# Split rings of six pairs, filled four ahead, in layer 1 of a two-layer graph network

## The chip, the cores and the metric

One core of a Trainium2 chip. The time is device microseconds of one execution; lower is better. The kernel is written by hand, with explicit semaphores on every engine: TensorE (PE in the profile) multiplies, VectorE (DVE), ScalarE (ACT) and GpSimd (POOL) compute or issue transfers, SyncE (SP) issues transfers and relays semaphores.

## The reference

6250 nodes of 512 values and 100,000 edges, sorted by destination. The destinations are 6250 u^2 for uniform u, so nodes of low number have many edges and nodes of high number few.

```python
deg = maximum(segment_sum(ones, dst), 1)
h = relu(layernorm(x))
x = x + L0(h)          # attention over 8 heads: project, scores, softmax by dst, weighted sum of h[src]
h = relu(layernorm(x))
m = segment_sum(h[src], dst) / deg
y = h @ W_self.T + m @ W_neigh.T + bias
x = x + layernorm(y) * gamma + beta
```

All of it is float32. The change concerns the last four lines, called layer 1.

## The kernel before

**Tiles and pairs.** The nodes are 49 tiles of 128. The edges are 784 tiles of 128, taken as 392 pairs. A pair is 256 gathered rows of 512 values, side by side in 1024 columns (`GW`) of 128 partitions. `bounds` gives for each node tile `lo` and `hi`, the first and last pair that have edges of it. A pair on the border is used by both tiles: as the last of the one and as the first (`first1`) of the next. The pairs `lo+1` to `hi` are called the rest pairs of a tile here; each pair but the first of all is a rest pair of one tile only. Tile 0 has 56 rest pairs, tile 4 has 13, tiles 18 to 24 six, the last ones four.

**Layer 1, per pair.** GpSimd gathers the pair with two indirect transfers into one of the eight slots of `g_ring` (L648). SyncE waits until both have landed and counts `in1` (L571). ScalarE copies the pair to float32r, `hi_r` (`split`, L825), and puts the indices of the pair eight later into `idx_ring`. VectorE subtracts, `lo_r = g_ring - hi_r` (`new_pair1`, L1673), which frees the slot of `g_ring`. VectorE also makes the two one-hot matrices of the pair's edges (`hot_rest`, L1610), one buffer for each half. TensorE adds four products of 512 columns to the tile's bank: one-hot times `hi_r` and times `lo_r`, for each half (`step1`, L1105).

`hi_r` and `lo_r` are rings of three slots (`WORK`). ScalarE may overwrite a slot after these waits, and it fills one pair ahead of the one that the tile is at:

```python
def slot_free(eng, firsts, u, done_f, done_b):
    wait(eng, done_f, firsts)
    wait(eng, done_b, u)
...
rest_of(act, lo, hi, lambda u: new_pair1(d, u + 1))      # ScalarE, per rest pair u
```

TensorE counts `done_b1` up by one at the end of each rest pair; it starts at 3 (`WORK`). VectorE's order for rest pair u is: wait `done_a1 >= u`, one-hot of the first half; wait `done_b1 >= u + 2`, one-hot of the second half; wait for `hi_r` of the next pair, subtract. All engines run their instructions in the order written.

**Layer 1, per tile.** In `tile1` of TensorE (L1144) the dense work of earlier tiles stands between the pairs: after the first pair the bias and the tile's own rows times `W_self` (`own1`, L1124: a float32 product of one row of ones with the bias row, then four float32 products of 512 columns), after the second and third pair the mean of the neighbours times `W_neigh` (L1134), then eight transposes, and then the other rest pairs. ScalarE and VectorE do the moments, the scaling and the stores of earlier tiles between the pairs too (`between1`, L869 and L1692). The weights of layer 1 lie in `scan`, which layer 0 uses until its last transposes; SyncE loads them after it has relayed the last gather of layer 0 (L565).

Of the kernel before, what the change touches and what calls it, by code (L numbers as in the profile page):

```python
# [13 lines left out]
F32 = mybir.dt.float32  # L14
F32R = mybir.dt.float32r
BF16 = mybir.dt.bfloat16
I32 = mybir.dt.int32
I16 = mybir.dt.int16
ALU = mybir.AluOpType
ACT = mybir.ActivationFunctionType  # L20
AX = mybir.AxisListType

N_NODES, N_EDGES, DIM, HEADS = 6250, 100000, 512, 8
HEAD_DIM = DIM // HEADS
P = 128
KC = DIM // P
# [3 lines left out]
TILES = -(-N_EDGES // (P * CHUNKS)) * CHUNKS  # L30
TPC = TILES // CHUNKS
CHUNK = TPC * P
PAIRS = TILES // 2
# [10 lines left out]
EPS = 1e-5  # L44
SLOPE = 0.2
RING = 8
WEIGHED, WORK = 5, 3
ACT_HEADS = 4
AHEAD = 2
GW = 2 * DIM  # L50
EW = HEADS + 1
COUNT_STEPS, PLACE_STEPS = 8, 17
# [9 lines left out]
def wait(eng, sem, value):  # L62

    if not (isinstance(value, int) and value <= 0):
        eng.wait_ge(sem, value)


def ring(buf, u, depth, width):

    return buf[:, bass.ds((u % depth) * width, width)]  # L70


def gnn_kernel(nc, x, src, dst, dist, w0t, b0, att_src, att_dst, wst, wnt, bias, gamma, beta, out):
# [17 lines left out]
    with ctx:  # L91
        def sb(name, shape, dt=F32):
            return ctx.enter_context(nc.sbuf_tensor(name, shape, dt))
# [15 lines left out]
        row_as = sb("row_as", [P, DIM])  # L109
        row_ad = sb("row_ad", [P, DIM])  # L110

        src_e = sb("src_e", [P, TILES + 2 * (RING + 1)], I32)
        src_g = sb("src_g", [P, TILES], I32)
        dst_e = sb("dst_e", [P, TILES])
        same = sb("same", [P, CHUNK + 1], BF16)
# [40 lines left out]
        cont = sb("cont", [1, P])  # L156
# [11 lines left out]
            pass  # L168
        with nc.sbuf_tensor("msg", [P, WEIGHED * GW], F32) as msg:
            pass  # L170
        hi_r = sb("hi_r", [P, WORK * GW], F32R)
        lo_r = sb("lo_r", [P, WORK * GW], F32R)
        mT = [sb(f"mT{k}", [P, DIM]) for k in range(2)]
        yo = [sb(f"yo{k}", [P, DIM]) for k in range(2)]
        g_ring = sb("g_ring", [P, RING * GW])
# [2 lines left out]


        below = hn[0][0:64, 0:PAIRS]  # L180
        src_c = ex_buf[0:ROWS, 0:ROW_EDGES].bitcast(I32)
        dst_c = ex_buf[0:ROWS, ROW_EDGES:2 * ROW_EDGES].bitcast(I32)
        src_cf = ex_buf[0:ROWS, 2 * ROW_EDGES:3 * ROW_EDGES]
# [33 lines left out]
        es_m, ed_r = (ms[k][:, 0:n * HEADS] for k, n in ((0, 2 * BLOCKS), (1, NT)))  # L217
        iota_i, node_i = (md[1][:, a * P:a * P + n].bitcast(I32) for a, n in ((0, P), (1, NT + 1)))
        row_bias, row_gamma, row_beta = (scan[:, (2 * KC + q) * DIM:(2 * KC + q + 1) * DIM] for q in range(3))
        ones_r = cont[:, :]  # L220
        ex3 = ex_buf[:, :].rearrange("p (t h) -> p t h", h=EW)


# [110 lines left out]
        def rest_of(eng, lo, hi, body):  # L334

            with eng.If(lo < hi):
                with eng.Fori(lo + 1, hi + 1) as u:
                    body(u)
                eng.nop()
            eng.nop()  # L340

        def second_then_rest(eng, lo, hi, second, between, body, after=None, end=None, last=None):


            second_pair = nc.s_assert_within(lo + 1, 1, LAST_PAIR, skip_runtime_bounds_check_because="lo < hi")

            def if_second(step):
                with eng.If(lo < hi):
                    step()
                    eng.nop()  # L350
                eng.nop()

            if_second(lambda: second(second_pair))
            between()
            if after:
                if_second(lambda: after(second_pair))
            with eng.If(lo + 1 < hi):
                with eng.Fori(lo + 2, hi + 1) as u:
                    body(u)
                eng.nop()  # L360
            eng.nop()
            if end:
                end()
            if last:
                if_second(lambda: last(hi))
# [34 lines left out]
            eng.wait_ge(done_f, d)  # L400
            eng.wait_ge(done_b, lo + WORK)

        def slot_free(eng, firsts, u, done_f, done_b):

            wait(eng, done_f, firsts)
            wait(eng, done_b, u)

        def load_row(eng, row, of, signal):
            eng.dma_start(row[:, :], of.rearrange("(a n) -> a n", a=1).to_broadcast([P, DIM])).then_inc(signal, 16)

# [2 lines left out]
        def _(sp):  # L413
# [142 lines left out]
            move(TPC - 1, 0, TPC // 2)  # L556


            with sp.Fori(0, PAIRS // RING) as i:
                for k in range(RING):  # L560
                    sp.wait_ge(g_in[k], 32 * (i + 1))
                    sp.sem_inc(in0, 1)  # L562
            sp.sem_inc(in0, AHEAD - 1)

            sp.dma_start(ws.rearrange("p (k n) -> p k n", k=KC),  # L565
                         wst.rearrange("(k p) n -> p k n", p=P)).then_inc(s_w1, 16)
            sp.dma_start(wn.rearrange("p (k n) -> p k n", k=KC),
# [2 lines left out]
                load_row(sp, row, of, s_w1)  # L570
            with sp.Fori(0, PAIRS // RING) as i:  # L571
                for k in range(RING):
                    sp.wait_ge(g_in[k], 32 * (i + 1) + 32 * (PAIRS // RING))
                    sp.sem_inc(in1, 1)


        @block.gpsimd
# [98 lines left out]
        def _(act):  # L676
# [148 lines left out]
            def split(u):  # L825

                act.wait_ge(in1, u + 1)
                act.activation(ring(hi_r, u, WORK, GW), ring(g_ring, u, RING, GW), ACT.Copy).then_inc(hi1, 1)  # L828
                stage(u + RING, idx1)

            def new_pair1(d, u):
                slot_free(act, d + 1, u, done_f1, done_b1)
                split(u)

            def transposed1(d, k):
# [49 lines left out]
            def tile1(d, k):  # L885
                lo, hi = bounds(act, d)
                between1(d, k, lo)
                rest_of(act, lo, hi, lambda u: new_pair1(d, u + 1))

            load_h1(0, 0)  # L890
            load_h1(1, 1)
            for u in range(2):
                split(u)
            node_tiles(act, tile1, 6)
            for d in range(NT, NT + 4):
# [8 lines left out]
        def _(pe):  # L904
# [180 lines left out]
            node_tiles(pe, tile0, 4)  # L1085


            pe.wait_ge(m_one, 1)
            pe.sem_inc(done_a1, 1)
            pe.sem_inc(done_b1, WORK)  # L1090
            pe.wait_ge(s_w1, 80)

            def add1(k, one_hot, u, t, start):
                for part in (hi_r, lo_r):
                    last = mm(ps[k][:, :], one_hot[:, :], part[:, bass.ds((u % WORK) * GW + t * DIM, DIM)],  # L1095
                              start=start and part is hi_r, stop=True, skip_group_check=True)
                return last

# [25 lines left out]
            def own1(d, k):  # L1124

                pe.wait_ge(m_hT, d + 1)
                wait(pe, n_yn, d - 1)
                mm(ps[6 + k][:, :], ones_r, row_bias[0:1, :], start=True, stop=False)  # L1128
                for c in range(KC):
                    last = mm(ps[6 + k][:, :], hT[k][:, c * P:(c + 1) * P], ws[:, c * DIM:(c + 1) * DIM],  # L1130
                              start=False, stop=False)
                last.then_inc(m_self, 1)
# [50 lines left out]
        def _(dve):  # L1183
# [489 lines left out]
            def new_pair1(u):  # L1673

                dve.wait_ge(hi1, u + 1)
                tt(ring(lo_r, u, WORK, GW), ring(g_ring, u, RING, GW), ring(hi_r, u, WORK, GW).bitcast(F32),  # L1676
                   ALU.subtract).then_inc(lo1, 1)

            def moments1(d, k):
# [20 lines left out]
            def tile1(d, k):  # L1700
                lo, hi = bounds(dve, d)

                def hots(u):
                    hot_rest(u, k, ohr_rest, hot_a1, hot_b1, done_a1, done_b1)

                def body(u):
                    hots(u)
                    new_pair1(u + 1)
                def between():
                    between1(d, k)  # L1710
                    if in_tiles(d + 1):
                        if from_tile(d, 1):
                            tile_done(dve, d, lo, done_f1, done_b1)
                        new_numbers(d + 1, 1 - k)
                        hot_first(1, d + 1, hi, 1 - k, ohr_first, hot_f1, done_f1)
                second_then_rest(dve, lo, hi, hots, between, body, after=lambda u: new_pair1(u + 1))

            dve.memset(ones_r, 1.0).then_inc(m_one, 1)
            for u in range(2):
                new_pair1(u)  # L1720
            new_numbers(0, 0)
            hot_first(1, 0, 0, 0, ohr_first, hot_f1, done_f1)
# [25 lines left out]
```

## Time and profile before

| | us |
|---|---|
| median of three runs (lowest, highest) | 3310.05 (3306.38, 3316.54) |
| the profiled execution | 3318.13 |
| its span, first to last instruction | 3316.3 |
| preparation, node projection, edge terms, softmax weights | 0 to 881 |
| layer 0, pairs | 881 to 1970 |
| layer 1 | 1978 to 3317 |

The trace is one execution. Stages were read from the timeline. A matmul's duration in the rows overlaps that of the next one, so the distance of two starts tells what one costs. A float32 product of 512 columns appears as two instructions.

### The profile page before, as it was taken

Reading aid. Unit: us, or ns where it says so; the run is one execution under the profiler, and the core shown is the slowest. Engines: PE = TensorE matmul, PEld = TensorE weight load, DVE = VectorE, ACT = ScalarE, POOL = GpSimd, SP = SyncE. Lnnn points to the kernel's source line nnn. Section 1 sums busy time; section 2 is a strip of 40 time slices with the busy share of each in tenths; the row PEclk is TensorE's granted clock in tenths of the full one; section 3 lists DMA queues with packets and bytes.
Section 4 is the critical chain, followed back from the end, with each engine's and each line's share of the span. In section 5 each row is a group of like instructions: output and inputs, shape, how many; then the busy total and the mean of one; then the engine's idle time right before and its main releaser. Section 6 shows DMA issues by size and latency. Waiting matters only on the chain.

```text
span 3316.3 us, 69830 instructions
## 1 busy us (share of the span) xinstructions
PE 2734.7 (82%) x11615; PEld 1538.8 (46%) x11616; DVE 2160.7 (65%) x4390; ACT 1319.3 (40%) x3738; POOL 2308.8 (70%) x2074
## 2 busy tenths in 40 slices
PE   6887999871499999999999966677788888888997
PEld 2434776550255555555555433334444444444443
DVE  7786665454766666666666765556667777666665
ACT  2330000001345555555666653334444454444443
POOL 3556777775477777777777648887878877766561
PEclk9997998775699999999999985557788999989898
DMA  4553443320367777777777766566666677656552
GB/s 116 136 148 91 118 120 95 77 47 6 111 197 203 214 216 221 229 230 233 239 240 231 228 217 172 170 172 180 187 203 200 201 213 218 201 177 191 165 176 90
DMA packets 237136, 570.23 MB, mean 172 GB/s; under 512 B 69163, under 2 KB 69164, under 8 KB 236970
## 3 DMA queue, kind: packets, MB, share of 16 engines
q0 software_dynamic: 137984, 412.77, 44.4%
q10 hardware_dynamic: 65538, 132.16, 12.1%
q1 hardware_dynamic: 33576, 24.88, 2.7%
q8 instruction: 12, 0.20, 0.0%
q14 instruction: 26, 0.21, 0.0%
HBM read 515.71 MB, written 52.54 MB: 171 GB/s over the span
## 4 chain that ended last, share of the span: by engine, by line
PE 40%; issue 19%; POOL 13%; DVE 11%; DMA 9%; DVEq 3%; ACT 2%; ACTq 1%; POOLq 0%; SPq 0%
PE bank L1095 11%; PE bank L1059 11%; POOL es_r L637 9%; PE bank L1130 7%; DMA g_ring<-h_tab,idx_ring 6%; PE bank L1139 5%; POOL g_ring L656 4%; PE bank L1128 2%; PE bank L958 2%; DVE st L1204 1%; PE bank L1061 1%; DMA xt<-x 1%; DVE lo_r L1676 1%; DVE ohr_rest L1445 1%; DVE hn L1628 1%
## 5 line engine op out<-in xcount | busy, mean ns | idle before, releaser
L656 POOL DMA_INDIRECT g_ring<-h_tab,idx_ring x1568 | 1771.7, 1130 | 672.2 <-issue 406.1
L1059 PE MATMUL bank<-msg,oh_rest 128*128 x1560 | 855.2, 637 | 69.8 <-DVE oh_rest L1445 53.8
L828 ACT ACTIVATE hi_r<-g_ring (+1 forms) x392 | 414.3, 1058 | 624.7 <-PE bank L1095 325.9
L1676 DVE TENSOR_TENSOR lo_r<-g_ring,hi_r (+1 forms) x392 | 480.2, 1225 | 199.4 <-ACT hi_r L828 180.6
L1095 PE MATMUL bank<-hi_r,ohr_rest 128*128 x780 | 424.5, 544 | 188.2 <-DVE ohr_rest L1445 187.9
L751 ACT ACTIVATE msg<-g_ring,coef (+1 forms) x1572 | 418.2, 336 | 284.4 <-SPq L562 164.8
L637 POOL DMA_INDIRECT es_r<-es_tab,st_i x392 | 408.1, 1041 | 131.1 <-issue 128.1
L1061 PEld LDWEIGHTS bank<-ex_buf,oh_rest 128*128 128x128 f32 x1560 | 296.4, 190 | 373.2 <-issue 373.2
L1599 DVE TENSOR_TENSOR msg<-g_ring,coef (+1 forms) x393 | 377.6, 961 | 134.6 <-SPq L562 84.9
L1445 DVE TENSOR_SCALAR oh_rest<-iod,dst_e 128x128 f32<-128x128 f32 x780 | 237.9, 314 | 213.1 <-PE bank L1061 180.6
L1445 DVE TENSOR_SCALAR ohr_rest<-iod,dst_e 128x128 fp32r<-128x128 f32 x780 | 213.6, 296 | 238.5 <-PE bank L1095 216.3
L1095 PE MATMUL bank<-lo_r,ohr_rest 128*128 x780 | 352.1, 451 | 0.0
L1095 PEld LDWEIGHTS bank<-hi_r,ohr_rest 128*128 128x128 f32 x780 | 169.5, 217 | 367.0 <-issue 345.4
L1007 PE MATMUL bank<-es,g_ring 128*128 128x200 bf16 x2352 | 302.0, 271 | 0.0
L1059 PEld LDWEIGHTS bank<-msg,oh_rest 128*128 128x128 f32 x1560 | 235.1, 190 | 85.9 <-issue 85.1
L1130 PE MATMUL bank<-scan,hT 128*128 128x512 f32 x392 | 230.7, 743 | 0.0
L1061 PE MATMUL bank<-ex_buf,oh_rest 128*128 x1560 | 222.6, 215 | 0.0
L723 ACT COPY ex_buf<-edf 128x512 f32<-128x512 f32 (+1 forms) x13 | 8.2, 633 | 535.8 <-DVE edf L1518 535.8
L1007 PEld LDWEIGHTS bank<-es,g_ring 128*128 128x128 bf16 x2352 | 197.7, 104 | 47.5 <-issue 11.8
L728 ACT COPY idx_ring<-src_e (+1 forms) x800 | 145.6, 184 | 137.9 <-DVE scan L1533 49.1
L1095 PEld LDWEIGHTS bank<-lo_r,ohr_rest 128*128 128x128 f32 x780 | 174.6, 224 | 43.9 <-issue 22.5
L958 PE MATMUL bank<-g_ring,hT 128*128 128x512 f32 x392 | 183.7, 614 | 0.0
(187 smaller groups left out, 2820.1 us busy)
## 6 DMA issues: line engine op xcount, KB each, us to landing
ex_buf<-node_tab ACTq DMA_DIRECT2D x49, 512.0 KB
g_ring<-h_tab,idx_ring POOLq DMA_INDIRECT x1568, 3.8
xt<-x ACTq DMA_DIRECT2D x94, 256.0 KB, 3.7
h_tab<-ho SPq DMA_DIRECT2D x49, 256.0 KB, 2.9
ex_buf<-low_rows ACTq DMA_DIRECT2D x49, 256.0 KB
x_tab<-hn ACTq DMA_DIRECT2D x49, 256.0 KB, 4.2
h_tab<-ho ACTq DMA_DIRECT2D x49, 256.0 KB
ho<-h_tab ACTq DMA_DIRECT2D x49, 256.0 KB, 4.2
```

The source lines that it names most:

```text
L637: pool.indirect_dma_start(es_r[k][:, c * HEADS:(c + 1) * HEADS], None, es_tab, bass.IndirectOffsetOnAxis(ap=st_i[k][:, c:c + 1], axis=0)). ...
L656: pool.indirect_dma_start(g_ring[:, k * GW + t * DIM:k * GW + (t + 1) * DIM], None, table, bass.IndirectOffsetOnAxis(ap=idx_ring[:, 2 * m ...
L751: last = act.activation(msg[:, bass.ds((u % WEIGHED) * GW + col, HEAD_DIM)], g_ring[:, bass.ds((u % RING) * GW + col, HEAD_DIM)], ACT.Copy ...
L828: act.activation(ring(hi_r, u, WORK, GW), ring(g_ring, u, RING, GW), ACT.Copy).then_inc(hi1, 1)
L1007: last = mm(o, ohv[k][q][:, edges], es3[:, (3 * q + m) * SPREAD:(3 * q + m + 1) * SPREAD], start=False, stop=(q == 1 and m == 2), skip_gro ...
L1059: mm(ps[k][:, :], one_hot[:, :], msg[:, bass.ds((u % WEIGHED) * GW + t * DIM, DIM)], start=start, stop=True, skip_group_check=True)
L1061: return mm(ps[2 + k][:, 0:EW], one_hot[:, :], ex_buf[:, bass.ds((2 * u + t) * EW, EW)], start=start, stop=True, skip_group_check=True)
L1095: last = mm(ps[k][:, :], one_hot[:, :], part[:, bass.ds((u % WORK) * GW + t * DIM, DIM)], start=start and part is hi_r, stop=True, skip_gr ...
L1130: last = mm(ps[6 + k][:, :], hT[k][:, c * P:(c + 1) * P], ws[:, c * DIM:(c + 1) * DIM], start=False, stop=False)
L1445: return ts(o, iod[k][:, :], dst_e[:, bass.ds(2 * u + t, 1)], None, ALU.is_equal)
L1599: tt(msg[:, bass.ds((u % WEIGHED) * GW, heads * HEAD_DIM)].rearrange("p (a e) -> p a e", e=HEAD_DIM), g_ring[:, bass.ds((u % RING) * GW, h ...
L1676: tt(ring(lo_r, u, WORK, GW), ring(g_ring, u, RING, GW), ring(hi_r, u, WORK, GW).bitcast(F32), ALU.subtract).then_inc(lo1, 1)
```

## The change

The two rings get six slots (`SPLIT`) and lie in `ex_buf` and `coef`, which layer 0 no longer needs by then; the space of the old ones stays reserved. Copies and residuals are made four pairs ahead (`EARLY`) instead of one; five pairs are split before the first one-hot of layer 1 instead of two. The wait for the slot names one semaphore, `done_b1 >= u - SPLIT + 1 + WORK` for the pair u that is filled. The bias is a product in bfloat16: the float32 row is taken apart into three bfloat16 rows (partitions 0, 32 and 64 of 96, the others zero) that are added by a block of ones and zeros. VectorE prepares these rows at the start of layer 1. The weights are loaded by SyncE once the last transposes that read `scan` are done, ahead of the relay of layer 0's gathers.

```diff
-WEIGHED, WORK = 5, 3
+WEIGHED, WORK, SPLIT = 5, 3, 6
-AHEAD = 2
+AHEAD, EARLY = 2, 4
-        hi_r = sb("hi_r", [P, WORK * GW], F32R)
-        lo_r = sb("lo_r", [P, WORK * GW], F32R)
+        past_msg = sb("past_msg", [P, 2 * WORK * GW])
+        hi_r = ex_buf[:, 0:SPLIT * GW].bitcast(F32R)
+        lo_r = coef[:, 0:SPLIT * GW].bitcast(F32R)
-        ones_r = cont[:, :]
+        spare = 2 * KC * DIM + 3 * DIM
+        bias_b = scan[0:96, spare:spare + DIM // 2].bitcast(BF16)
+        ones_b = scan[0:96, spare + DIM // 2:spare + DIM // 2 + P // 2].bitcast(BF16)
...
 SyncE, before the relay of layer 0
+            sp.wait_ge(t_bt, -(-TPC // 4))
             sp.dma_start(ws ...); sp.dma_start(wn ...); three load_row    (these stood after the relay)
...
+            sp.sem_inc(in1, EARLY - 1)
...
 ScalarE
-                act.activation(ring(hi_r, u, WORK, GW), ring(g_ring, u, RING, GW), ACT.Copy).then_inc(hi1, 1)
+                act.activation(ring(hi_r, u, SPLIT, GW), ring(g_ring, u, RING, GW), ACT.Copy).then_inc(hi1, 1)
             def new_pair1(d, u):
-                slot_free(act, d + 1, u, done_f1, done_b1)
+                act.wait_ge(done_b1, u - SPLIT + 1 + WORK)
                 split(u)
-                rest_of(act, lo, hi, lambda u: new_pair1(d, u + 1))
+                rest_of(act, lo, hi, lambda u: new_pair1(d, u + EARLY))
-            for u in range(2):
+            for u in range(EARLY + 1):
                 split(u)
...
 TensorE
-            pe.wait_ge(m_one, 1)
+            pe.wait_ge(m_one, 14)
-                    last = mm(ps[k][:, :], one_hot[:, :], part[:, bass.ds((u % WORK) * GW + t * DIM, DIM)],
+                    last = mm(ps[k][:, :], one_hot[:, :], part[:, bass.ds((u % SPLIT) * GW + t * DIM, DIM)],
-                mm(ps[6 + k][:, :], ones_r, row_bias[0:1, :], start=True, stop=False)
+                mm(ps[6 + k][:, :], ones_b, bias_b, start=True, stop=False)
...
 VectorE
-                    new_pair1(u + 1)
+                    new_pair1(u + EARLY)
-                second_then_rest(dve, lo, hi, hots, between, body, after=lambda u: new_pair1(u + 1))
-            dve.memset(ones_r, 1.0).then_inc(m_one, 1)
-            for u in range(2):
+                second_then_rest(dve, lo, hi, hots, between, body, after=lambda u: new_pair1(u + EARLY))
+            part_b, rest_f = ex_buf[:, 6 * GW:6 * GW + DIM // 2].bitcast(BF16), ex_buf[:, 6 * GW + DIM // 2:6 * GW + DIM // 2 + DIM]
+            dve.wait_ge(s_w1, 80)
+            dve.memset(bias_b, 0.0).then_inc(m_one, 1)
+            dve.memset(ones_b, 0.0).then_inc(m_one, 1)
+            dve.wait_ge(m_one, 2)
+            for m in range(3):
+                copy(part_b, rest_f if m else row_bias[:, :]).then_inc(m_one, 1)
+                dve.wait_ge(m_one, 4 * m + 3)
+                tt(rest_f, rest_f if m else row_bias[:, :], part_b, ALU.subtract).then_inc(m_one, 1)
+                copy(bias_b[32 * m:32 * m + 1, :], part_b[32 * m:32 * m + 1, :]).then_inc(m_one, 1)
+                dve.memset(ones_b[32 * m:32 * m + 1, :], 1.0).then_inc(m_one, 1)
+                dve.wait_ge(m_one, 4 * m + 6)
+            for u in range(EARLY + 1):
                 new_pair1(u)
```

## Rows read from the trace of the kernel before

**Rows 1.** The page, busy time of each engine.

```profile
PE 2734.7 (82%) x11615; PEld 1538.8 (46%) x11616; DVE 2160.7 (65%) x4390; ACT 1319.3 (40%) x3738; POOL 2308.8 (70%) x2074
```

**Rows 2.** Stretches of layer 1: span, busy time (instructions) per engine, granted clock, DMA share, GB/s.

```profile
2200.00:2400.00 200.00, 150.70 (x383) 81.83 (x381) 120.61 (x228) 82.76 (x148) 160.05 (x132) 0.73 0.64 183
2627.00:2800.00 173.00, 150.73 (x478) 81.69 (x479) 130.96 (x257) 87.79 (x159) 137.95 (x116) 0.98 0.71 215
2800.00:3000.00 200.00, 178.71 (x528) 94.23 (x528) 134.38 (x265) 88.61 (x160) 139.96 (x117) 0.91 0.64 191
```

**Rows 3.** Waits from 2627 to 3272 us: total us, times, longest us.

```profile
ACT hi_r L828 <- PE bank L1095: 226.1, 99, 7.3
...
POOL g_ring L656 <- DVE lo_r L1676: 95.2, 31, 5.7
...
PE bank L1095 <- DVE ohr_rest L1445: 36.3, 76, 0.8
...
DVE lo_r L1676 <- ACT hi_r L828: 3.1, 2, 2.0
```

**Rows 4.** Timeline of one tile of five rest pairs: start us, us, engine, line, operation [idle <-releaser].

```profile
3040.09 0.50 PE L1095 MATMUL bank<-hi_r,ohr_first 128*128 x1 [0.62 <-issue]
...
3041.22 1.12 PE L1128 MATMUL bank<-scan,cont 1*128 1x512 f32 x2
...
3042.27 3.70 PE L1130 MATMUL bank<-scan,hT 128*128 128x512 f32 x8
...
3045.41 0.79 PE L1095 MATMUL bank<-hi_r,ohr_rest 128*128 x1
...
3048.05 0.79 PE L1095 MATMUL bank<-hi_r,ohr_rest 128*128 x1
...
3051.88 0.47 PE L1095 MATMUL bank<-hi_r,ohr_rest 128*128 x1
...
3052.65 0.40 PE L1095 MATMUL bank<-lo_r,ohr_rest 128*128 x1
...
3053.21 0.29 DVE L1445 TENSOR_SCALAR ohr_rest<-iod,dst_e 128x128 fp32r<-128x128 f32 x1 [0.18 <-PE bank L1095]
...
3053.32 0.49 PE L1095 MATMUL bank<-hi_r,ohr_rest 128*128 x1 [0.27 <-DVE ohr_rest L1445]
...
3053.41 1.06 ACT L828 ACTIVATE hi_r<-g_ring  x1 [2.38 <-PE bank L1095]
...
3053.59 1.23 DVE L1676 TENSOR_TENSOR lo_r<-g_ring,hi_r  x1
...
3054.73 0.47 DVE L1445 TENSOR_SCALAR ohr_rest<-iod,dst_e 128x128 fp32r<-128x128 f32 x2
...
3055.30 0.49 PE L1095 MATMUL bank<-hi_r,ohr_rest 128*128 x1 [0.79 <-DVE ohr_rest L1445]
...
3057.64 0.58 PE L1095 MATMUL bank<-hi_r,ohr_first 128*128 x1 [1.15 <-issue]
```

**Rows 5.** Timeline, first matmul of tiles 4, 14 and 48.

```profile
2331.22 0.79 PE L1095 MATMUL bank<-hi_r,ohr_first 128*128 x1
...
2627.77 0.76 PE L1095 MATMUL bank<-hi_r,ohr_first 128*128 x1 [1.11 <-issue]
...
3272.53 0.49 PE L1095 MATMUL bank<-hi_r,ohr_first 128*128 x1 [0.66 <-DVE lo_r L1676]
```

**Rows 6.** Timeline, a tile whose own-row matmuls ran at the lower clock.

```profile
2811.68 5.40 PE L1130 MATMUL bank<-scan,hT 128*128 128x512 f32 x8
```

**Rows 7.** Timeline, one pair in the part of layer 1 that waits for gathers.

```profile
2059.09 1.06 ACT L828 ACTIVATE hi_r<-g_ring  x1 [2.04 <-SPq L574]
...
2060.53 1.23 DVE L1676 TENSOR_TENSOR lo_r<-g_ring,hi_r  x1 [1.56 <-ACT hi_r L828]
```

**Rows 8.** Timeline, the weight load, and the first residual of layer 1.

```profile
1952.51 0.40 SPq L565 DMA_DIRECT2D scan<-wst  x1
...
1984.51 1.23 DVE L1676 TENSOR_TENSOR lo_r<-g_ring,hi_r 128x1024 fp32r<-128x1024 f32 x1 [9.60 <-ACT hi_r L828]
```

More of the change, by code:

```diff
@@ L110, in gnn_kernel @@
         row_ad = sb("row_ad", [P, DIM])
-        src_e = sb("src_e", [P, TILES + 2 * (RING + 1)], I32)
+        src_e = sb("src_e", [P, TILES + 2 * (RING + EARLY)], I32)
         src_g = sb("src_g", [P, TILES], I32)
@@ L401, in tile_done @@
             eng.wait_ge(done_b, lo + WORK)
-        def slot_free(eng, firsts, u, done_f, done_b):
-            wait(eng, done_f, firsts)
-            wait(eng, done_b, u)
         def load_row(eng, row, of, signal):
@@ L556, in _ @@
             move(TPC - 1, 0, TPC // 2)
[L559 to L563, printed above, removed]
+            sp.wait_ge(t_bt, -(-TPC // 4))
             sp.dma_start(ws.rearrange("p (k n) -> p k n", k=KC),
@@ L572, in _ @@
                 for k in range(RING):
+                    sp.wait_ge(g_in[k], 32 * (i + 1))
+                    sp.sem_inc(in0, 1)
+            sp.sem_inc(in0, AHEAD - 1)
+            with sp.Fori(0, PAIRS // RING) as i:
+                for k in range(RING):
                     sp.wait_ge(g_in[k], 32 * (i + 1) + 32 * (PAIRS // RING))
                     sp.sem_inc(in1, 1)
+            sp.sem_inc(in1, EARLY - 1)
         @block.gpsimd
@@ L1675, in new_pair1 @@
                 dve.wait_ge(hi1, u + 1)
-                tt(ring(lo_r, u, WORK, GW), ring(g_ring, u, RING, GW), ring(hi_r, u, WORK, GW).bitcast(F32),
+                tt(ring(lo_r, u, SPLIT, GW), ring(g_ring, u, RING, GW), ring(hi_r, u, SPLIT, GW).bitcast(F32),
                    ALU.subtract).then_inc(lo1, 1)
```

## The prediction

> **What bounds the kernel now.** I read the page's busy shares first [rows 1]: TensorE leads with 82%, GpSimd has 70%, and no single engine bounds all of it, so I read the stages. Everything edited but the place of the weight load acts in layer 1, from 1978 us. The stretches [rows 2] show two regimes there. Up to some 2600 us GpSimd's gathers set the pace: 132 in 200 us, two per pair, so 3.03 us a pair, while the clock of TensorE averages 0.73. From about 2627 us (tile 14) TensorE is the late one, clock 0.98 and then 0.91. The waits of that part [rows 3] agree: GpSimd now waits 95.2 us for residuals (its ring is full), ScalarE waits 226.1 us for TensorE, and VectorE waits only 3.1 us for ScalarE's `hi_r`. That last number is the one the change touches.
>
> Inside a tile of the second regime [rows 4], measured from the tile's first matmul: the second pair starts at 5.32 us, the third 2.64 later, the fourth 3.84, the fifth 1.44, the sixth 1.98, and the next tile 2.34 (1.82 in every other tile of the timeline; I use 2.06). Dense products hide everything up to the fourth pair. After it a loop of TensorE and VectorE decides: the fourth pair's last matmul ends at 3052.65 + 0.40 = 3053.05; VectorE makes the second one-hot at 3053.21, the next residual at 3053.59 (1.23), the one-hots at 3054.73, and the sixth pair starts at 3055.30. So a pair starts 2.25 us after the end of the pair two before it. A pair lasts 1.17 (3051.88 to 3053.05), so two pairs take 3.42, which gives the 1.44 and 1.98 in turn.
>
> **The change, part by part.**
>
> Ring of six, four ahead, slot freed by the next step. The residual of pair u+4 is made where that of u+1 was, and the number per pair stays one, so VectorE and ScalarE do the same work. What moves is the start of ScalarE's copy. Before, the copy for u+1 waited for `done_b1` >= u+1. The counter starts at 3 and gains 1 per pair, so this is the end of pair u-2. Now the copy for u+4 waits for u+4-6+1+3 = u+2, the end of pair u-1. VectorE's second one-hot of pair u waits for that same event, and its next instruction is the residual that needs the copy. Before, the copy was one pair early. Now copy and residual stand in series behind the same end. ScalarE starts 0.36 after it (3053.41), works 1.06, and a residual that waits for its copy starts 0.38 after the copy's end (2059.09 + 1.06 to 2060.53 [rows 7]). So the residual starts 1.80 after the pair's end, where rows 4 has 0.54: 1.26 later. The sixth pair follows the end of the fourth by 3.51 instead of 2.25, and two pairs take 3.51 + 1.17 = 4.68 instead of 3.42. Queued behind the waiting residual on VectorE are the next pair's one-hots, and TensorE waits for those. The greater distance doesn't help, since the residual stands between two one-hots in VectorE's order whatever pair it serves.
>
> With 4.68 per two pairs from the fourth on (1.44 and 3.24 in turn), a tile with an odd number of rest pairs above three ends 1.25, 2.4 us later (five, seven); an even number above four costs 1.15, 2.35 (six, eight), and all even ones some 0.5 more. In these VectorE ends its last residual late, and the third pair's one-hot of the next tile is the first to feel it.
>
> Bias in bfloat16. The float32 bias takes from 3041.22 to 3042.27, 1.05. One pass of 512 columns takes (3052.65 - 3051.88) / 3 = 0.26, so the saving is 0.79 per tile at full clock. I take one pass for the new matmul; at worst the saving is nothing (two float32 passes' time), at best 1.05.
>
> Net per tile, at the clock of rows 4: four rest pairs -0.3, five +0.45, six +0.9, seven +1.65, eight +2.0. Counted in the timeline, the 34 tiles from tile 14 to 47 [rows 5] are 9, 13, 8, 3 and 1 of these, which gives -2.7 + 5.9 + 7.2 + 5.0 + 2.0 = **+17.4 us**.
>
> Clock. At the durations of rows 4 these 34 tiles would take 597 us (15.3, 17.3, 18.8, 20.7 and 22.3 each); they took 3272.53 - 2627.77 = 644.8. The other 48 us are tiles whose own-row matmuls ran at 1.2 GHz, 5.40 for eight [rows 6] against 3.70 [rows 4]: 17 of 34 tiles, 2.8 us each. The clock fell there after the sparse end of a tile. The change puts 1.25 us more idle into that end in 25 of 34 tiles. I take three quarters of the tiles as slowed instead of half: 8 more x 2.8 = **+22 us**. Bounds: none more (0), and all of them (+48).
>
> Tiles 4 to 13 (13 to 7 rest pairs). They took 2627.77 - 2331.22 = 296.6 [rows 5], the pace of the gathers (98 pairs x 3.03 = 297). With 2.34 a pair in place of 1.71 TensorE needs 285 at full clock (36.4 for thirteen pairs down to 22.4 for seven), and these tiles ran slow in front too (2.4 us each in the timeline). So TensorE becomes the bound here: 285 + 24 - 2 = 307, **+10 us**. Between 0 and +25. Tiles 0 to 3 stay with the gathers (two pairs take 4.68, the gathers 6.06).
>
> Distance. In the regime of the gathers VectorE now waits for pair u+4 before it lets TensorE go on with u+1, so TensorE runs three pairs further behind, as it does from the first tile on (five splits before the first one-hot, not two). Where TensorE becomes the bound that backlog is still to be done: 3 x 3.03 = **+9 us**. Between 0 and 9.
>
> Bias rows on VectorE: three rounds of copy and subtraction of 128x512 (0.7 each, by the 512-column additions of the timeline), 5 to 6 us in all, lie in the 9.60 us that it idled before the first residual [rows 8]. Should the cover fail, they cost 6 once. The weights' five DMA issues at 0.40 [rows 8] move ahead of SyncE's first counts of layer 0: 2 us, of which most fall before the weights of the edges are done. I take +1, between 0 and 10 if the gathers feel the 2.8 MB. At the end of layer 0 nothing waited for them. The last two bias products save 1.6.
>
> Sum: 17.4 + 22 + 10 + 9 + 1 - 1.6 = +58. On the profiled execution (3318.1, its span 3316.3) that is 3376; the median of the runs is 8 lower, so **3368 us**.
>
> A rule bears on the clock term. The window from 2800 us has clock 0.91 though TensorE is busy 178.7 of 200 us [rows 2]. The Trainium skill, "TensorE: Matmul & The Clock Gate", section "A second HAM failure mode: psum-queue depth-cycling", says that short idles between groups of matmuls, if frequent enough, make the clock oscillate and throughput fall by the re-throttling. The trace agrees that short gaps suffice; taken as the rule for every tile here it is the third case below.
>
> **Rivals.**
> 1. The clock dips stay as they are. For: tiles with six rest pairs kept 1.00 more often than those with four. Against: idle is added just where it falls. Then +58 - 22 = +36 less some in tiles 4 to 13: 3343.
> 2. The clock falls in every tile, and in tails too. For: in the regime of 3.03 per pair it is at half most of the time. Then +48 instead of +22, and pairs at half clock add some 0.4 each in the longer tails (56 pairs past the fifth in tiles 4 to 17): +58 + 26 + 22 = +106, 3416. The rule of the Trainium skill named above would give this.
> 3. Faster: the copy isn't late. If TensorE's end reaches ScalarE as early as the old one did, or the deeper ring lets VectorE find copies ready (that the change does what its words say), the loop stays at 3.42 and the bias counts: 34 x 0.79 = 27, some 1.2 instead at lower clock, 32, and 9 of distance back: -23, 3287. It decides for faster once the copy ends less than 0.2 us after VectorE's second one-hot. Against: the two waits name the same event.
> 4. No change: residual late by half of what I compute, dips unchanged, distance nil: +17 becomes about -5.
>
> **Chances.** Forecast 0.37, dips unchanged 0.23, every tile 0.20, copy not late 0.13, no change 0.07. 0.3% (10 us) is about what can be told here. Slower 0.80, same 0.07, faster 0.13. The range leaves out the faster case and the upper end of the second: 3303 to 3420; slower cases alone, 3335 to 3420.
>
> **What would show it.** Right: VectorE's waits after 2627 us have `lo_r` behind `hi_r` at 100 us or more, not 3.1; fifth-to-sixth starts near 3.2; tile 0 starts about 9 us later after the first gather; bias matmul about 0.4 or less; clock below 0.91 after 2800. Wrong: a tail rhythm still of 1.44 and 1.98, GpSimd never waiting for residuals, or layer 0 longer by over 3 us.

## The result, and the profile after

The changed kernel takes 3322.6 us (median of 14 runs, 3315.9 to 3341.8); the kernel before, run beside it, 3307.2 (14 runs, 3293.7 to 3321.4). The ratio is 1.0049, 95% interval 1.003 to 1.0068: 16 us slower. The forecast was 58 us slower. The direction held, and the rhythm inside a tile came out within a hundredth (1.45 and 3.24 against 1.44 and 3.24); the size didn't, and the profile shows which terms were wrong. The profiled execution took 3326.0 us with a span of 3324.2, that is 7.9 more than before.

The engines are as busy as before (answers to [rows 1]):

```profile
PE 2715.5 (82%) x11566; PEld 1557.9 (47%) x11567; DVE 2154.5 (65%) x4406; ACT 1325.2 (40%) x3744; POOL 2288.0 (69%) x2074
```

The same three stretches (to [rows 2]). From 2627 us the clock is lower than before, 0.86 and 0.88:

```profile
2200.00:2400.00 200.00, 151.72 (x376) 86.38 (x376) 118.88 (x225) 82.31 (x148) 159.17 (x135) 0.68 0.65 185
2627.00:2800.00 173.00, 140.28 (x417) 78.88 (x416) 114.18 (x227) 78.72 (x140) 122.53 (x103) 0.86 0.63 187
2800.00:3000.00 200.00, 170.16 (x512) 95.24 (x511) 132.89 (x269) 90.77 (x163) 135.96 (x112) 0.88 0.62 188
```

The waits from 2627 to 3283 us, which cover tiles 14 to 47 (to [rows 3]; the rings are now called `ex_buf` and `coef`). VectorE's residual waited 3.1 us for ScalarE's copy before, and now 134.9 us in 107 pairs:

```profile
ACT ex_buf L828 <- PE bank L1095: 267.3, 131, 6.3
...
DVE coef L1676 <- ACT ex_buf L828: 134.9, 107, 1.4
...
POOL g_ring L656 <- DVE coef L1676: 97.6, 37, 4.2
...
PE bank L1095 <- DVE ohr_rest L1445: 75.1, 80, 2.1
```

A tile of five rest pairs (to [rows 4]):

```profile
3067.70 0.79 PE L1095 MATMUL bank<-ex_buf,ohr_first 128*128 x1 [0.65 <-issue]
...
3069.57 0.65 PE L1128 MATMUL bank<-scan 96*128 96x512 bf16 x1
...
3070.02 5.50 PE L1130 MATMUL bank<-scan,hT 128*128 128x512 f32 x8
...
3074.95 0.79 PE L1095 MATMUL bank<-ex_buf,ohr_rest 128*128 x1
...
3081.43 0.48 PE L1095 MATMUL bank<-ex_buf,ohr_rest 128*128 x1
...
3082.22 0.39 PE L1095 MATMUL bank<-coef,ohr_rest 128*128 x1
...
3082.93 0.49 PE L1095 MATMUL bank<-ex_buf,ohr_rest 128*128 x1 [0.33 <-DVE ohr_rest L1445]
...
3082.98 1.06 ACT L828 ACTIVATE ex_buf<-g_ring  x1 [2.38 <-PE bank L1095]
...
3084.41 1.23 DVE L1676 TENSOR_TENSOR coef<-g_ring,ex_buf  x1 [1.36 <-ACT ex_buf L828]
...
3085.55 0.48 DVE L1445 TENSOR_SCALAR ohr_rest<-iod,dst_e 128x128 fp32r<-128x128 f32 x2
...
3086.12 0.49 PE L1095 MATMUL bank<-ex_buf,ohr_rest 128*128 x1 [2.01 <-DVE ohr_rest L1445]
...
3088.44 0.79 PE L1095 MATMUL bank<-ex_buf,ohr_first 128*128 x1 [1.13 <-issue]
```

The fourth pair starts at 3081.43 and ends at 3082.22 + 0.39 = 3082.61. Copy at 3082.98, which is after this end, and residual at 3084.41 serve the same turn of the loop; the sixth pair starts at 3086.12, 3.51 us after the end, as forecast (2.25 before). The fifth starts 1.50 after the fourth and the sixth 3.19 after it; in the other tiles it is 1.45 and 3.24. The front of this tile shows the other thing: the bias is one instruction, and the own-row products took 5.50, so the clock was low there. In a tile at full clock the bias costs 0.23 where the float32 one cost 1.05:

```profile
3160.27 0.39 PE L1128 MATMUL bank<-scan 96*128 96x512 bf16 x1
3160.50 3.60 PE L1130 MATMUL bank<-scan,hT 128*128 128x512 f32 x8
```

Layer 1 by parts, from the first matmul of tiles 0, 4, 14 and 48. The 34 tiles from 14 on are taken apart further: the front is first to second pair, its best value times 34 is its length at full clock, what is above it is put down to the clock, and the tail is fourth pair to last. The clock records bear this out: half of the time that these fronts spent at a granted clock of 1.2 GHz is 46 us before, 37 in the changed kernel, 88 in `e2_bias_f32`, 82 in `e3_before_late` and 15 in `e9_before_128rows`, each within 4 us of its column "front above best".

| us | tiles 0-3 | tiles 4-13 | tiles 14-47 | best front | front above best | tiles slowed by over 1 us | tail |
|---|---|---|---|---|---|---|---|
| before | 341.6 | 296.6 | 644.8 | 5.30 | 45 | 17 | 126 |
| changed | 327.1 | 310.5 | 645.2 | 4.28 | 35 | 12 | 166 |
| `e1_release_sooner` | 341.4 | 296.7 | 584.2 | 4.28 | 11 | 6 | 134 |
| `e2_bias_f32` | 320.9 | 323.7 | 718.8 | 5.30 | 84 | 24 | 164 |
| `e3_before_late` | 323.2 | 327.8 | 711.3 | 5.30 | 78 | 20 | 163 |
| `e4_before_bf16_bias` | 342.7 | 295.0 | 587.8 | 4.28 | 15 | 8 | 133 |
| `e5_bias_f32_128rows` | 343.3 | 310.6 | 652.3 | 4.91 | 26 | 11 | 166 |
| `e6_bias_bf16_1row` | 328.4 | 309.7 | 658.0 | 4.56 | 44 | 15 | 166 |
| `e9_before_128rows` | 338.9 | 296.4 | 605.6 | 4.91 | 15 | 8 | 129 |
| `e12_bias_and_halves` | 303.6 | 276.2 | 586.3 | 4.28 | 9 | 4 | 132 |

These are single profiles. A second one of either kernel (`e10_changed_again`, `e11_before_again`) gave 641.8 and 646.9 us for tiles 14 to 47 with 12 and 16 tiles slowed, so these columns repeat within a few us. Tiles 0 to 3 repeat less well: `e11_before_again` took 332.6 there, 9.0 less than the first profile.

The difference of 7.9 us in parts: layer 1's first matmul comes 11.0 later, tiles 0 to 3 take 14.5 less, tiles 4 to 13 13.9 more, tiles 14 to 47 0.4 more, the end 2.9 less. That 0.4 is itself a sum: tail +40, second to fourth pair +6, length of the fronts -35, clock in the fronts -10, and 1 less from a tile's last pair to the next tile.

### The profile page after: what moved, and what is told of

It reads as the page before. It is cut to its first block, busy times and chain, and to the rows that moved or that the text cites. A ratio compares the mean times of both kernels' runs of the same rounds, so it can differ in the third digit from the quotient of the medians.

```text
span 3324.2 us, 69754 instructions
## 1 busy us (share of the span) xinstructions
PE 2715.5 (82%) x11566; PEld 1557.9 (47%) x11567; DVE 2154.5 (65%) x4406; ACT 1325.2 (40%) x3744; POOL 2288.0 (69%) x2074
## 4 chain that ended last, share of the span: by engine, by line
PE 37%; issue 19%; POOL 13%; DVE 10%; DMA 10%; ACT 5%; DVEq 4%; ACTq 2%; SPq 0%; POOLq 0%
PE bank L1095 13%; PE bank L1059 10%; POOL es_r L637 9%; DMA g_ring<-h_tab,idx_ring 6%; PE bank L1130 5%; POOL g_ring L656 4%; PE bank L1139 4%; ACT ex_buf L828 2%; PE bank L958 2%; DMA xt<-x 1%; DVE st L1204 1%; PE bank L1061 1%; DVE ohr_rest L1445 1%; DMA es_r<-es_tab,st_i 1%; DMA st_i<-src_g 1%
## 5 line engine op out<-in xcount | busy, mean ns | idle before, releaser
L656 POOL DMA_INDIRECT g_ring<-h_tab,idx_ring x1568 | 1752.2, 1117 | 696.1 <-issue 404.4
L1676 DVE TENSOR_TENSOR coef<-g_ring,ex_buf (+1 forms) x395 | 483.8, 1225 | 366.4 <-ACT ex_buf L828 358.6
L828 ACT ACTIVATE ex_buf<-g_ring (+1 forms) x395 | 417.6, 1057 | 655.8 <-PE bank L1095 532.3
L1095 PE MATMUL bank<-ex_buf,ohr_rest 128*128 x780 | 452.9, 581 | 220.9 <-DVE ohr_rest L1445 219.4
L1095 PEld LDWEIGHTS bank<-ex_buf,ohr_rest 128*128 128x128 f32 x780 | 184.2, 236 | 420.4 <-issue 395.6
L1095 PE MATMUL bank<-coef,ohr_rest 128*128 x780 | 381.2, 489 | 0.0
L1445 DVE TENSOR_SCALAR ohr_rest<-iod,dst_e 128x128 fp32r<-128x128 f32 x780 | 205.2, 292 | 84.7 <-PE bank L1095 66.3
L1095 PEld LDWEIGHTS bank<-coef,ohr_rest 128*128 128x128 f32 x780 | 192.6, 247 | 44.4 <-issue 19.1
L1130 PE MATMUL bank<-scan,hT 128*128 128x512 f32 x392 | 197.3, 651 | 0.0
```

Of the source, the lines that this page charges most:

```text
L656: pool.indirect_dma_start(g_ring[:, k * GW + t * DIM:k * GW + (t + 1) * DIM], None, table, bass.IndirectOffsetOnAxis(ap=idx_ring[:, 2 * m ...
L828: act.activation(ring(hi_r, u, SPLIT, GW), ring(g_ring, u, RING, GW), ACT.Copy).then_inc(hi1, 1)
L1095: last = mm(ps[k][:, :], one_hot[:, :], part[:, bass.ds((u % SPLIT) * GW + t * DIM, DIM)], start=start and part is hi_r, stop=True, skip_g ...
L1445: return ts(o, iod[k][:, :], dst_e[:, bass.ds(2 * u + t, 1)], None, ALU.is_equal)
L1676: tt(ring(lo_r, u, SPLIT, GW), ring(g_ring, u, RING, GW), ring(hi_r, u, SPLIT, GW).bitcast(F32), ALU.subtract).then_inc(lo1, 1)
```

## The experiments

**The late copy alone, and undone.** `e1_release_sooner` is the changed kernel with the slot given back at the end of pair u-2:

```diff
-                act.wait_ge(done_b1, u - SPLIT + 1 + WORK)
+                act.wait_ge(done_f1, d + 1)
+                act.wait_ge(done_b1, u - SPLIT + WORK)
```

> The changed kernel, but ScalarE may fill a slot at the end of pair u-2 of the tile (and the tile's first pair) instead of u-1; all else stays. Theory A (copy and residual in series behind one event cost 1.26 us per two pairs of a tile's end): pairs after the fourth start 1.44 and 1.98 us apart again instead of 1.45 and 3.24, the 34 tiles from 14 on save some 42 us, so about 45 us less than the changed kernel, near 3277, ratio to before 0.991. VectorE's waits for the copy after 2640 us fall from 128 us to under 10. Rival B (the lateness is harmless, the distance of four pairs and the load at the start cost the time): as the changed kernel, ratio 1.005. On the gathers: if VectorE's one-hots lengthen them by where they fall, tile 0 goes back from 2.80 to about 3.04 us a pair, as VectorE is tied to the landing again; if the deeper ring made them faster, it stays at 2.80.

Measured: 3256.9 us beside 3303.3, ratio 0.9867 (0.9834 to 0.990); VectorE's waits for the copy between 2640 and 3240 us fall from 122.0 to 16.3 us. `e3_before_late` does the reverse to the kernel before, and nothing else:

```diff
-                slot_free(act, d + 1, u, done_f1, done_b1)
+                slot_free(act, d + 1, u + 1, done_f1, done_b1)
```

> The kernel before, with the wait for a slot one pair later and nothing else (ring of three, one pair ahead, float32 bias, weights where they were). Theory A: the fifth and later pairs start 1.44 and 3.24 apart, 42 us in tiles 14 to 47 and some 5 more ahead of them, near 3352, ratio 1.014. Rival B: no change, ratio 1.000. If more idle at a tile's end makes the clock fall more often, as the prediction took it, 20 us more: ratio 1.02.

Measured: 3392.2 us, ratio 1.0275 (1.0239 to 1.031): +89 us by one number in one wait. The waits of `e3_before_late` between 2640 and 3240 us have the line that the changed kernel has; the kernel before had 1.1 us there:

```profile
DVE lo_r L1676 <- ACT hi_r L828: 116.6, 99, 1.3
```

So the late copy was real and cost more than expected: in the table the tail of tiles 14 to 47 grows by 37 us, near the 42 expected, and the front loses 33 more to the clock. Tiles 4 to 13 lose 31 more, and tiles 0 to 3 gain 18. In the changed kernel, taking it out gives 66 us. The pace of the gathers went as the expectation had it: with the copy in time again, tile 0 takes 3.10 us a pair instead of 2.79. The cause that it named, the one-hots, is tested below.

**The bias.** `e2_bias_f32` puts the float32 bias of one row back into the changed kernel, `e4_before_bf16_bias` puts the bfloat16 bias into the kernel before:

```diff
-                mm(ps[6 + k][:, :], ones_b, bias_b, start=True, stop=False)
+                mm(ps[6 + k][:, :], ones_r, row_bias[0:1, :], start=True, stop=False)
```

> The changed kernel with the bias as a float32 product of one row again. Theory A: the short bias saved 0.79 us a tile at full clock and about twice that where the clock is low, so this one is 27 to 40 us slower than the changed kernel, near 3355, ratio to before 1.014. Rival C (the third pair waits for VectorE's one-hots anyway, first to third pair 7.7 us in many tiles, so the bias bought little): 5 to 15 us slower, ratio 1.008.

> The kernel before with the bfloat16 bias and nothing else (weights still loaded after layer 0's relay). Theory A: 0.79 us less in each of 34 tiles at full clock, more at low clock: 27 to 40 us less, near 3275, ratio 0.990. Rival C: TensorE would wait for VectorE at the third pair instead: 5 to 15 us less, ratio 0.997.

Measured: 3407.4 us, ratio 1.0309 (1.0274 to 1.0345), and 3249.4 us, ratio 0.9805 (0.9755 to 0.9855). The bias is worth 85 us in the changed kernel and 54 in the kernel before, both above all that was expected. The table splits the first: tiles 14 to 47 go from 718.8 to 645.2, of which 1.02 x 34 = 35 is length and 84 - 35 = 49 is clock, with some 10 us given back behind the front, 6 of them between the second and the fourth pair. In `e2_bias_f32` 17 of the 34 tiles look like this, bias 2.00 and own rows 5.21 instead of 1.05 and 3.70:

```profile
2943.07 2.07 PE L1129 MATMUL bank<-scan,cont 1*128 1x512 f32 x2
2945.07 5.21 PE L1131 MATMUL bank<-scan,hT 128*128 128x512 f32 x8
```

**Length or rows?** The float32 bias is a product over one row (1\*128 in its row of the trace). `e5_bias_f32_128rows` and `e9_before_128rows` keep the product float32 and long, but over 128 rows, the other rows multiplied by zeros; `e6_bias_bf16_1row` is short and has one row.

```diff
+        ones_f = ...                       # 128 x 128: row 0 ones, others zero
-                mm(ps[6 + k][:, :], ones_r, row_bias[0:1, :], start=True, stop=False)
+                mm(ps[6 + k][:, :], ones_f, row_bias[:, :], start=True, stop=False)
```

> The changed kernel with the bias as a float32 product of 128 rows (a block whose first row is ones, the others zeros, times the bias in every row), so as long as the float32 product of one row in e2_bias_f32 but over all rows of the array. Theory D (a product over one row leaves the array idle enough that the clock falls at the start of a tile; this is the 48 us that the bfloat16 bias gave beyond its own length): only the length comes back, 1.02 us in 49 tiles; tiles slowed at their start stay as few as in the changed kernel (12 to 16 of 34), ratio to before 1.015. Rival E (length alone: a longer product ahead of the dense block is paid twice at low clock and moves the rest): as e2_bias_f32, 20 or more tiles slowed, ratio 1.031.

> The changed kernel with the bfloat16 bias product over one row (the two lower parts of the bias are left out). Same length as over 96 rows. Theory D: slightly more tiles slowed, as one short product over one row is little idle: ratio 1.005 to 1.012. Rival E: exactly as the changed kernel, 1.005.

> The kernel before with the float32 bias product over 128 rows instead of one, nothing else. Theory D (a product over one row costs more at its place and lets the clock fall): second pair of a tile at best at 4.91 us instead of 5.30, and fewer tiles slowed: 35 to 45 us less than before, ratio 0.988. Rival E (length alone): 13 us less (0.39 in 34 tiles), ratio 0.996.

Measured: `e5_bias_f32_128rows` 3337.2 us, ratio 1.0105 (1.0041 to 1.0168), `e6_bias_bf16_1row` 3338.1, 1.013 (1.0071 to 1.019), `e9_before_128rows` 3258.5, 0.9848 (0.9796 to 0.990). `e9_before_128rows` changes neither type, nor number of products, nor order of the kernel before, adds only multiplications by zero (its ones lie in `scan` instead of `cont`), and is 49 us faster; bfloat16 with 96 rows gives 54, and the two intervals overlap. Its best front is 0.39 shorter, 13 us in 34 tiles, and the clock's part falls from 45 to 15. Length alone would have given the 0.996 of rival E, which lies outside its interval. On the changed kernel it is the same: from `e2_bias_f32` to `e5_bias_f32_128rows` tiles 14 to 47 fall from 718.8 to 652.3 us by the rows alone, and bfloat16 brings 7 more. So the larger part of what the bias brought came from the rows, not from the type. `e6_bias_bf16_1row` has as many columns as the changed kernel's product and is slower (the intervals just miss each other); of its 13 us in tiles 14 to 47 nearly 10 are length, 0.28 a tile. It changes the rows and not the place of the operands, so the place isn't the cause there. The front shows where the 0.39 is: from the product's start to the own rows 1.05 with one row and 0.86 with 128, and 0.10 each ahead of the product and from the own rows to the second pair. In `e9_before_128rows`:

```profile
3060.45 1.02 PE L1129 MATMUL bank<-scan 128*128 128x512 f32 x2
...
3061.31 3.59 PE L1131 MATMUL bank<-scan,hT 128*128 128x512 f32 x8
```

The clock's records show when it fell. In the kernel before, 11 of the 17 slowed tiles still had the full clock when the bias started: in 5 it fell during the bias, in 6 during the own rows behind it. The tile of [rows 6] is one of the 6 (first its bias, then two stretches with the granted clock as third number from the end):

```profile
2810.62 1.12 PE L1128 MATMUL bank<-scan,cont 1*128 1x512 f32 x2
```

```profile
2809.00:2812.00 3.00, 2.50 (x7) 1.26 (x8) 2.71 (x7) 1.36 (x3) 2.39 (x3) 1.00 0.94 354
2812.00:2816.00 4.00, 4.00 (x6) 1.54 (x5) 2.94 (x7) 1.79 (x4) 3.38 (x3) 0.57 0.71 231
```

`e11_before_again` has 9 such tiles of 16. With 128 rows (`e9_before_128rows`) and with bfloat16 over 96 (`e4_before_bf16_bias`) there is none: in all 8 tiles that each of these two still slows the clock was low when the bias started, as it was in all 12 of the changed kernel. Why a product over one row does this is not shown.

The granted clock says the same (third number from the end), in a window of `e9_before_128rows` and then in the same of `e2_bias_f32`; before it was 0.91 [rows 2]:

```profile
2800.00:3000.00 200.00, 176.17 (x581) 100.19 (x582) 149.64 (x297) 97.46 (x177) 146.09 (x124) 0.99 0.70 211
```

```profile
2800.00:3000.00 200.00, 173.27 (x472) 91.45 (x472) 120.81 (x243) 82.32 (x147) 119.88 (x102) 0.83 0.56 168
```

With zeros in the other rows TensorE does 581 matmuls in these 200 us at 0.99, the kernel before 528 at 0.91, and the changed kernel with the float32 bias 472 at 0.83.

**The gathers in tiles 0 to 3.** The prediction left them at 3.03 us a pair; the changed kernel did 2.79. GpSimd's gathers from 2010 to 2150 us (busy us, mean ns, idle before), before and changed:

```profile
L656 POOL DMA_INDIRECT g_ring<-h_tab,idx_ring x91 | 112.8, 1239 | 27.7 <-issue 27.7
```

```profile
L656 POOL DMA_INDIRECT g_ring<-h_tab,idx_ring x101 | 110.5, 1094 | 30.8 <-issue 30.8
```

The mean hides two kinds. These are two gathers in turn of the kernel before, beside the residual of [rows 7], which ends at 2061.76:

```profile
2059.70 0.95 POOL L656 DMA_INDIRECT g_ring<-h_tab,idx_ring  x1 [0.30 <-issue]
...
2060.96 1.62 POOL L656 DMA_INDIRECT g_ring<-h_tab,idx_ring  x1 [0.30 <-issue]
```

`e7_narrow_hots` makes the one-hots of layer 1 8 columns wide, which leaves out most of the sums.

> The kernel before, whose one-hots in layer 1 are written only 8 columns wide (the other 120 stay zero; the sums are left out for them). It measures what VectorE's one-hots do to GpSimd's gathers. If a gather is stretched by the one-hot that falls into it: gathers between 2010 and 2150 us fall from 1239 ns to about 950 to 1000 and tile 0 from 3.08 to about 2.5 us a pair. If the residual or the queue stretches them: they stay above 1200 ns and tile 0 above 3.0.

Measured, one run: 1246 ns and 3.09 us a pair, 3325.3 us in all. The theory of the one-hots gets no support from it, though the test is a weak one: two narrow one-hots still take 0.36 us, two wide ones 0.48. Its timeline gave the next theory:

```profile
2061.55 1.23 DVE L1677 TENSOR_TENSOR lo_r<-g_ring,hi_r  x1 [1.71 <-ACT hi_r L828]
...
2061.94 1.66 POOL L656 DMA_INDIRECT g_ring<-h_tab,idx_ring  x1 [0.30 <-issue]
...
2062.69 0.36 DVE L1445 TENSOR_SCALAR ohr_rest<-iod,dst_e 128x8 fp32r<-128x8 f32 x2
...
2063.90 0.94 POOL L656 DMA_INDIRECT g_ring<-h_tab,idx_ring  x1 [0.30 <-issue]
...
2064.53 1.22 DVE L1677 TENSOR_TENSOR lo_r<-g_ring,hi_r  x1 [1.48 <-ACT hi_r L828]
...
2065.14 1.43 POOL L656 DMA_INDIRECT g_ring<-h_tab,idx_ring  x1 [0.30 <-issue]
...
2067.71 1.23 DVE L1677 TENSOR_TENSOR lo_r<-g_ring,hi_r  x1 [1.68 <-ACT hi_r L828]
...
2068.12 1.62 POOL L656 DMA_INDIRECT g_ring<-h_tab,idx_ring  x1 [0.30 <-issue]
```

The residual ends at 2062.78 and the gather that began inside it ends at 2063.60, 0.82 later; the same at 2065.75 and 2066.57, and at 2068.94 and 2069.74. The gather of 2063.90, which began before a residual, took 0.94. The changed kernel obeys it too: a residual ends at 2063.24, the gather of 2062.80 at 2064.06. Between 2010 and 2150 us it holds for every gather of both kernels: before, 45 of 90 begin under a residual and end 0.82 or 0.83 after it, and the other 45 take 0.95; in the changed kernel it is 50 of 100, with 0.82 to 0.83 and 0.94 to 0.95.

```profile
2060.02 1.22 POOL L656 DMA_INDIRECT g_ring<-h_tab,idx_ring  x1 [0.30 <-issue]
...
2060.58 1.06 ACT L828 ACTIVATE ex_buf<-g_ring  x1 [1.67 <-PE bank L1095]
...
2061.55 0.94 POOL L656 DMA_INDIRECT g_ring<-h_tab,idx_ring  x1 [0.30 <-issue]
...
2062.01 1.23 DVE L1676 TENSOR_TENSOR coef<-g_ring,ex_buf  x1 [1.19 <-ACT ex_buf L828]
...
2062.80 1.26 POOL L656 DMA_INDIRECT g_ring<-h_tab,idx_ring  x1 [0.30 <-issue]
```

`e8_narrow_residual` tests it:

```diff
-                tt(ring(lo_r, u, WORK, GW), ring(g_ring, u, RING, GW), ring(hi_r, u, WORK, GW).bitcast(F32),
-                   ALU.subtract).then_inc(lo1, 1)
+                tt(ring(lo_r, u, WORK, GW)[:, 0:64], ring(g_ring, u, RING, GW)[:, 0:64],
+                   ring(hi_r, u, WORK, GW)[:, 0:64].bitcast(F32), ALU.subtract).then_inc(lo1, 1)
```

> The kernel before, with VectorE's residual only 64 columns wide in layer 1 (the other residual columns are zero, so the products lose their lower part). Theory F (a gather that starts while the residual runs ends only 0.82 us after the residual's end, as at 2061.94, 2065.14 and 2068.12 us in e7_narrow_hots): gathers between 2010 and 2150 us take about 950 ns instead of 1239, tile 0 goes at 2.5 us a pair instead of 3.08. Rival (ScalarE's copy or the queue stretches every second gather): above 1200 ns and 3.0.

```profile
L656 POOL DMA_INDIRECT g_ring<-h_tab,idx_ring x112 | 106.4, 950 | 34.1 <-issue 30.8 <-ACT idx_ring L728 1.8 <-DVE lo_r L1676 1.5
```

950 ns on average, and tile 0 at 2.51 us a pair; the whole kernel, with most of the residual left out, took 3158.6 us in its one run. So a gather that begins under the residual is held until the residual is over. This run also settles the one-hots, which have their full width here: 46 gathers between 2010 and 2150 us begin under one and take 0.94 to 1.01 us, this one among them:

```profile
2012.10 0.56 DVE L1445 TENSOR_SCALAR ohr_rest<-iod,dst_e 128x128 fp32r<-128x128 f32 x2 [0.28 <-issue]
...
2012.41 0.95 POOL L656 DMA_INDIRECT g_ring<-h_tab,idx_ring  x1 [0.31 <-issue]
```

The Trainium skill has a rule that fits: "SBUF — State Buffer", section "Who interferes with whom", has a VectorE instruction with two SBUF inputs contend with a GpSimd instruction that reads SBUF. The trace agrees, with 0.82 us from the residual's end to the gather's; that it is the gather's read of its indices in `idx_ring` is not shown. The same section lets a `tensor_scalar` contend in some modes; `e8_narrow_residual` shows no such cost for the one-hots here.

Why the pace was 2.79 then: ScalarE's copy, and with it the residual, no longer follows the landing ([rows 7], `<-SPq`) but the end of a pair on TensorE (2060.58, `<-PE`), so the residual falls on other moments of the gathers. Each pair has one free gather and one that is held. The held one begins on average 0.51 us into the residual before and 0.81 in the changed kernel, and takes 1.54 and 1.24. With 0.95 for the free one and 0.30 behind each this gives 3.09 and 2.79; measured are 3.08 and 2.79. `e10_changed_again` gave 2.79 once more, and the kernel before 3.08 twice. The deeper ring isn't needed for it: `e3_before_late`, with a ring of three, went at 2.77. But `e5_bias_f32_128rows`, with the same late copy, went at 3.11 with gathers of 1256 ns, and its copies follow the landing again. So two rhythms are possible; what picks one wasn't tried.

> The changed kernel once more, for the spread of what single profiles show. If its tile 0 has two rhythms in which copy and gathers can lock (2.80 us a pair as in the changed kernel, 3.10 as in e5_bias_f32_128rows), it may show either; theory F says gathers of 0.95 and 1.25 us with the first, 0.95 and 1.35 to 1.7 with the second. 10 to 18 of the 34 tiles slowed at their start.

> The kernel before once more, for the same. Tile 0 at 3.04 to 3.10 us a pair, as ScalarE waits for the landing there in every pair; 14 to 22 of 34 tiles slowed.

Measured: 3316.4 us with 12 tiles slowed, and 3299.3 with 16.

**A better version.** `e12_bias_and_halves` is the kernel before with the bfloat16 bias and the residual in two halves:

```diff
+                for t in range(2):
+                    part = slice(t * DIM, (t + 1) * DIM)
+                    last = tt(ring(lo_r, u, WORK, GW)[:, part], ring(g_ring, u, RING, GW)[:, part],
+                              ring(hi_r, u, WORK, GW)[:, part].bitcast(F32), ALU.subtract)
+                last.then_inc(lo1, 1)
```

> The kernel before with the bfloat16 bias (as e4_before_bf16_bias) and the residual of a pair in two instructions of 512 columns instead of one of 1024. Theory F: a gather that meets a residual is held for one half (0.6 us) at most if it gets through between the halves, so tile 0 goes at 2.7 to 2.9 us a pair instead of 3.08 and tiles 0 to 13 (216 pairs) save 40 to 80 us; the loop at a tile's end grows by the second instruction's own cost, 0.1 us a pair: near 3200, ratio 0.967. If the gather is held until both halves are done: 3.08 as before and some 10 us more than e4_before_bf16_bias, ratio 0.984.

Measured: 3198.4 us beside 3307.4, ratio 0.9709 (0.9645 to 0.9774), 109 us faster than before and the fastest that computes everything. Against `e4_before_bf16_bias` tiles 0 to 3 take 39 us less and tiles 4 to 13 19 less; tile 0 goes at 2.67 us a pair.

```profile
L658 POOL DMA_INDIRECT g_ring<-h_tab,idx_ring x105 | 108.7, 1035 | 32.0 <-issue 28.6 <-ACT idx_ring L730 3.4
```

```profile
2062.23 1.29 DVE L1680 TENSOR_TENSOR lo_r<-g_ring,hi_r  x2 [0.98 <-ACT hi_r L830]
...
2063.12 1.23 POOL L658 DMA_INDIRECT g_ring<-h_tab,idx_ring  x1 [0.30 <-issue]
...
2064.65 0.95 POOL L658 DMA_INDIRECT g_ring<-h_tab,idx_ring  x1 [0.30 <-issue]
...
2064.76 1.29 DVE L1680 TENSOR_TENSOR lo_r<-g_ring,hi_r  x2 [0.84 <-ACT hi_r L830]
```

Both halves show as one row (x2, 1.29 us). The gather of 2063.12 began under the second half and took 1.23; the one of 2064.65 began before the halves and took 0.95.

## Why the prediction was wrong

By its own steps, on the profiled executions:

- **Ring of six, slot freed by the next step.** Right in mechanism and size: 3.51 us from a pair's end to the pair after the next, 1.45 and 3.24 in turn, tail +40 us in 34 tiles. Rival 3 (the copy isn't late) fell: 134.9 us of waits. The 0.5 us more for even numbers of rest pairs came out as 6 us in all between the second and fourth pairs, where it had made 9.
- **Clock.** This is the step that failed. Forecast +22 us, from 17 slowed tiles to 25; measured 45 to 35, so -10, and 17 slowed tiles to 12. The term was worked out for the late copy alone, and for that it was right in kind and somewhat small (+33, `e3_before_late`). The bias was left out of it, and it acts there the other way: `e2_bias_f32` against the changed kernel puts 49 us of clock beside 35 of length, and `e9_before_128rows` shows that most hangs on the one row. The prediction read the clock as falling after the sparse end of a tile. Its own example [rows 6] had the full clock up to 2812 us, behind the start of the own rows, and 10 more tiles were at full clock when their bias started. Rival 2 (every tile slowed) fell for the fronts; in one thing it was right, as the changed kernel spends 58 us at the lower clock behind the second pairs and the kernel before 0.3. That hardly lengthens the tail, which is 40 longer where the rhythm alone gives 37. Rival 1 (dips unchanged) came nearer than the forecast in this term, but its 3343 is still 20 above the measured time. Rival 4 (residual late by half, distance nil) fell: both came in full.
- **Bias in bfloat16.** Forecast 0.79 us a tile, 27 in all, "at best 1.05". The front got 1.02 shorter at full clock, 35 in all, which was within that. Costing the product by its time alone was the mistake, and its price is in the clock's term.
- So **tiles 14 to 47**: forecast +39, measured +0.4. Of the miss of 39, 32 are the clock and 8 the length of the bias.
- **Tiles 0 to 3**, "stay with the gathers": they did, but in tile 0 the gathers went 0.29 us a pair faster, and the four tiles took 14.5 us less, 13.0 of them in tile 0. The pace was taken as a constant of GpSimd, while the profile of before already had gathers of 0.95 and of 1.3 to 1.7 us in turn.
- **Tiles 4 to 13**: forecast +10, measured +13.9. That these are near is in part luck: the late copy alone costs 31 there (`e3_before_late`), and the bias, for which the sum has 2 at most, takes 13 back (`e2_bias_f32` against the changed kernel).
- **Distance** and start: forecast +10, measured 11.0 at the first matmul. From the first gather to the first matmul it is 11.1 us before and 20.0 in the changed kernel, so the 9 of the distance was right. The other 2.1 was there at the first gather, and that is within what one kernel does by itself: `e11_before_again` began its gathers 11.4 us earlier than the first profile of the same kernel. At the end little of the distance is left: `e1_release_sooner` and `e4_before_bf16_bias` reach tile 48 within 0.6 us of each other (3214.2, 3213.6), so the distance of four pairs and the ring of six brought nothing and cost nearly nothing.
- **End**: forecast -1.6, measured -2.9.

The kernel-wide account: the late copy alone +89 us, the bias -54 on the kernel before and -85 on top of the late copy, the rest within 15.

## What to carry to other kernels

When a ring gets deeper, compare the event that frees a slot with the event that the consumer waits for: a slot given back one step late put copy and residual in series and cost 89 us with a ring of three and 66 with a ring of six. When two edits both act on the clock, don't add their prices: here they did not sum. Price a small matmul at the front of a dense block by what the clock does around it, and where a product has one row, try it with zeros in the others: here that gave 49 us. A gather pace is not a constant of GpSimd: look at its single durations beside VectorE's two-input instructions, and split the long ones.

## What the hardware showed that I had not expected

- A float32 product over one row, 512 columns: next products 1.05 us after its start; over 128 rows with zeros: 0.86. The kernel with 128 rows was 49 us faster (ratio 0.9848). 8 instead of 17 of 34 tiles lost more than 1 us in front, and the 11 in which the clock fell during or behind the product were gone.
- A gather of GpSimd that begins while VectorE subtracts two SBUF operands ends 0.80 to 0.83 us after that instruction's end (its time is 0.95 us otherwise). With the subtraction cut to 64 columns the gathers take 950 ns on average; in halves, 1035.
- The one-hots, which read one SBUF matrix, don't hold the gathers: 46 gathers that begin under a one-hot of 128 columns in `e8_narrow_residual` take 0.94 to 1.01 us.
